# Six units of the split batch kept on chip, fold buffers in four chunks

### Which function is being tuned?

```python
# group norm, 32 groups of 2 channels, per image
m = jnp.mean(g, axis=(2, 3, 4), keepdims=True)
s = jnp.var(g, axis=(2, 3, 4), keepdims=True)
v = ((g - m) / jnp.sqrt(s + 1e-5)).reshape(v.shape)
# 8-bit activations with ONE scale for the whole tensor, ternary weights
xc = jnp.clip(v, -8.0, 8.0)
sx = jnp.maximum(jnp.max(jnp.abs(xc)), 1e-8) / 127.0
xq = jnp.clip(jnp.round(xc / sx), -127.0, 127.0) * sx
sw = jnp.maximum(jnp.mean(jnp.abs(w), axis=(1, 2, 3), keepdims=True), 1e-8)
wq = jnp.clip(jnp.round(w / sw), -1.0, 1.0) * sw
out = x + conv_1x1(xq, wq)
```

### What was edited?

- The two fold buffers of 128 x 1024, which filled a slot of their own, become four chunks of 128 x 256 that lie beside the statistics. A unit is folded in four adds of 256 columns, not two of 512, and a half in two, not one. Each add waits until the chunk that was in its buffer four chunks ago is summed.
- For the room, the columns of statistics are held for two groups of units at a time, and closed in six groups (`CLOSED`), not three. The unit means turn in four columns, the identity is made again after the last fold.
- The freed slot and one of the ring keep two more units of SPLIT: `KEPT` is 6. 10 units are loaded again, 5 early and 5 late, where 12 were, 7 early and 5 late. The own units of WHOLE start behind stream unit 153, not 149, and the last of them is loaded and reduced behind the eighth half.

The core of the diff:

```diff
@@ -25,8 +25,7 @@
 P = 128
 UNIT = 2048
 FOLD = 256
-PAIRS = 2
-ADDED = UNIT // (2 * PAIRS)
+CHUNKS = 4
 BANK = 512
 SLOTS = 27
 PIECE = 1024
@@ -34,17 +33,18 @@
 HALVED = 4
 BEHIND = 2
 PRODUCT_BUFS = 4
-KEPT = 4
-FOLD_SLOT_TURN = 5
+KEPT = 6
 SPLIT_EVERY = 8
 SPLIT_FROM = 16
 WHOLE_EVERY = 4
-WHOLE_FROM = 149
-CLOSED = (140, 180)
+WHOLE_FROM = 153
+WHOLE_BEHIND_HALF = (7,)
+CLOSED = (40, 80, 120, 160, 198)
+MEANS = 4
 HALF = UNIT // 2
 HALF_FOLD = FOLD // 2
 HALVED_UNITS = 8
-STATS = 135
+STATS = 134
 PITCH = UNIT + 256
 GROUPS_NORM = 32
 GN_EPS = 1e-5
...
-    FOLD_SLOT = SLOTS - 1
-    RING = FOLD_SLOT - UNITS_OF - KEPT
-    LATE = UNITS_OF - KEPT - RING - 1
+    RING = SLOTS - UNITS_OF - KEPT
+    LATE = UNITS_OF - KEPT - RING
...
+    for k, m in enumerate(WHOLE_BEHIND_HALF):
+        assert m % 2 == 1
+        own_after["own", WHOLE, UNITS_OF - len(WHOLE_BEHIND_HALF) + k] = UNITS + m
     items = []
     for n in range(UNITS):
         items.append(("stream", n))
         items += [item for item, at in own_after.items() if at == n]
-    items += [("half", UNITS + m) for m in range(HALVES)]
+    for n in range(UNITS, N):
+        items.append(("half", n))
+        items += [item for item, at in own_after.items() if at == n]
...
-    closings = [(None, SPLIT), closings[0], closings[1], (None, WHOLE), closings[2]]
+    starts, stops = (0,) + CLOSED, CLOSED + (N,)
+    GROUP = max(stop - start for start, stop in zip(starts, stops))
+    assert len(stops) % 2 == 0
+    closings = [(start, stop, None) for start, stop in zip(starts, stops)]
+    closed_after = {closing: closing[1] + 1 for closing in closings}
+    for t in (SPLIT, WHOLE):
+        closed_after[ended[t], ended[t], t] = ended[t] + 3
+    closings = sorted(closed_after, key=lambda closing: closed_after[closing])
     peaks_after = {ended[t] + 3: t for t in (SPLIT, WHOLE)}
     std_after = {ended[t] + 6: t for t in (SPLIT, WHOLE)}
...
 
     again = [("again", j) for j in range(UNITS_OF - KEPT)]
-    turn.insert(FOLD_SLOT_TURN, FOLD_SLOT)
     early, late = again[:len(turn)], again[len(turn):]
     for item in early:
         place(item, turn.pop(0))
...
-        levels = sb("levels", [P, LEVEL_BUFS, PIECE], I16)
-        ints = levels[:, :, :].bitcast(BF16)
-        before_levels = levels[:, :, :].rearrange("p b f -> p (b f)").bitcast(F32)
-
-        fold_space = slots[:, FOLD_SLOT, :]
-        SETUP_SLOT = FOLD_SLOT - 1
+        LEVELS = LEVEL_BUFS * PIECE // 2
+        STREAM_ROOM = CHUNKS * FOLD + 2 * P + 4 * GROUP + len(CLOSED) + 2 * OWN_BATCHES + MEANS
+        space = sb("levels", [P, max(LEVELS, STREAM_ROOM)])
+        levels = space[:, 0:LEVELS].bitcast(I16).rearrange("p (b f) -> p b f", b=LEVEL_BUFS)
+        ints = space[:, 0:LEVELS].bitcast(BF16).rearrange("p (b f) -> p b f", b=LEVEL_BUFS)
+
+        SETUP_SLOT = SLOTS - 1
         setup_space = slots[:, SETUP_SLOT, :]
...
-        stage1, small, fold_room = carve(before_levels), carve(setup_space), carve(fold_space)
-
-
-
-        folded = [fold_room(PAIRS * ADDED) for b in range(2)]
-
-
-        OWN = slice(N, N + OWN_BATCHES)
-        COLS = N + OWN_BATCHES
-        LATE_COLS = closings[-1][0]
-        neg_means = stage1(COLS)
-        square_sums = stage1(COLS)
-        peaks = stage1(COLS + 2)
-        var_eps = stage1(COLS)
+        stage1, small = carve(space[:, :]), carve(setup_space)
+
+
+
+        folded = [stage1(FOLD) for b in range(CHUNKS)]
+
+
+        square_sums = stage1(2 * GROUP)
+        all_peaks = stage1(2 * GROUP + OWN_BATCHES + len(CLOSED))
+        unit_means = stage1(MEANS)
+        own_means = stage1(OWN_BATCHES)
+
...
@@ -321,10 +349,7 @@
 
                     sp.wait_ge(w_lhsT_ready, 1)
                     sp.wait_ge(matrices_ready, 2)
-                if slot_of[item] == FOLD_SLOT:
-
-                    sp.wait_ge(item_summed, len(items))
-                elif old is not None and old[0] == "half":
+                if old is not None and old[0] == "half":
 
                     sp.wait_ge(squared, squared_at[old])
                 elif old is not None:
@@ -332,7 +357,7 @@
                     sp.wait_ge(reduced, reduced_at[old])
                     if old[0] == "own":
                         sp.wait_ge(squared, squared_at[old])
-                        sp.wait_ge(item_summed, at_item[old] + 1)
+                        sp.wait_ge(chunk_summed, summed_at[old])
 
             for item in items:
                 if item[0] == "own":
...
-                    pool.tensor_tensor(folded[i % 2][:, to:to + ADDED], held(item)[:, a:a + ADDED],
-                                       held(item)[:, b:b + ADDED], ALU.add).then_inc(pair_folded, 1)
+                for f in range(chunks_of(item)):
+                    if chunk >= CHUNKS:
+
+                        pool.wait_ge(chunk_summed, chunk - CHUNKS + 1)
+                    a, b = 2 * f * FOLD, (2 * f + 1) * FOLD
+                    pool.tensor_tensor(folded[chunk % CHUNKS], held(item)[:, a:a + FOLD],
+                                       held(item)[:, b:b + FOLD], ALU.add).then_inc(chunk_folded, 1)
+                    chunk += 1
+
+            pool.wait_ge(chunk_summed, chunk)
+            pool.memset(late_ident, 0.0).then_inc(late_cleared, 1)
+            pool.wait_ge(late_cleared, 1)
+            pool.affine_select(out=late_ident, in_=late_ident, compare_op=ALU.not_equal, fill=1.0, base=0,
+                               pattern=[[-1, P]], channel_multiplier=1).then_inc(late_ident_ready, 1)
 
         @block.scalar
...
             def own_squares(t, j):
                 act.wait_ge(*load_of(("own", t, j)))
...
+                at = own_after["own", t, j]
+                if at >= UNITS:
+
+                    act.wait_ge(reduced, reduced_at["half", at])
                 nc.scalar.activation(squares_junk, held(("own", t, j)), ACT.Square, bias=neg_shift[:, t:t + 1],
...
                                              accum_out=neg_rest[:, t:t + 1]).then_inc(rest_ready, 1)
                         act.wait_ge(rest_ready, t + 1)
-                        own_col = slice(N + t, N + t + 1)
-                        nc.scalar.activation(neg_means[:, own_col], neg_shift[:, t:t + 1], ACT.Identity,
+                        nc.scalar.activation(own_means[:, t:t + 1], neg_shift[:, t:t + 1], ACT.Identity,
                                              scale=1.0 / FIRST_OF, bias=neg_rest[:, t:t + 1]).then_inc(own_mean_ready, 1)
                         act.wait_ge(own_mean_ready, t + 1)
                         nc.scalar.activation(shift_sq[:, t:t + 1], neg_shift[:, t:t + 1], ACT.Square, scale=-1.0,
-                                             bias=neg_means[:, own_col]).then_inc(own_shift_ready, 1)
+                                             bias=own_means[:, t:t + 1]).then_inc(own_shift_ready, 1)
                     continue
                 n = item[1]
-                col = slice(n, n + 1)
+                col = col_of(n)
                 if item[0] == "half":
 
                     act.wait_ge(half_mean_ready, n - UNITS + 1)
-                    if n < UNITS + 2:
-
-                        act.wait_ge(squared, squared_at["own", WHOLE, UNITS_OF - 1])
-                    else:
+                    before = max(squared_at[item] for item, at in own_after.items() if at < n)
+                    act.wait_ge(squared, before)
+                    if n >= UNITS + 2:
 
                         act.wait_ge(reduced, reduced_at["half", n - 2])
...
@@ -653,35 +691,33 @@
                     if n >= UNITS + 2:
 
                         pe.wait_ge(half_mean_ready, n - UNITS - 1)
-                if item[0] == "half":
-
-                    pairs += 1
-                    pe.wait_ge(pair_folded, pairs)
-                    for at in range(0, ADDED, HALF_FOLD):
-                        mm = pe.matmul(to[:, 0:HALF_FOLD], neg_mean_half.broadcast_to([P, P]),
-                                       folded[i % 2][:, at:at + HALF_FOLD], start=at == 0, stop=at + HALF_FOLD == ADDED)
-                else:
-                    for f in range(PAIRS):
-
-                        pairs += 1
-                        pe.wait_ge(pair_folded, pairs)
-                        for at in range(f * ADDED, (f + 1) * ADDED, FOLD):
-                            mm = pe.matmul(to, sums, folded[i % 2][:, at:at + FOLD],
-                                           start=opens and at == 0, stop=closes and at + FOLD == PAIRS * ADDED)
-                mm.then_inc(item_summed, 1)
+                for f in range(chunks_of(item)):
+                    first, last = f == 0, f + 1 == chunks_of(item)
+                    part = folded[chunk % CHUNKS]
+                    chunk += 1
+                    pe.wait_ge(chunk_folded, chunk)
+                    if item[0] == "half":
+                        for at in range(0, FOLD, HALF_FOLD):
+                            mm = pe.matmul(to[:, 0:HALF_FOLD], neg_mean_half.broadcast_to([P, P]), part[:, at:at + HALF_FOLD],
```

(79 more changed lines are left out.)

66 lines of the change are left out of this document (28 added, 38 removed).

### What does the profiler show before the change?

The page is one execution under the profiler, slowest core; times in us unless marked ns, Lnnn a source line. Parts: engine busy times, 40 slices in busy tenths (PEclk is TensorE's granted clock), DMA queues, the critical chain, the costliest instruction groups (busy, mean ns, idle before and its releaser), DMA issues.

```text
span 937.6 us, 9864 instructions; the slowest of 8 cores (932.0 to 937.6 us)
## 1 busy us (share of the span) xinstructions
PE 635.7 (68%) x2255; PEld 368.9 (39%) x2255; DVE 760.2 (81%) x485; ACT 720.3 (77%) x1052; POOL 641.3 (68%) x528
## 2 busy tenths in 40 slices
PE   3877777676767777776777676777767677466660
PEld 2544444444444444444444444444444446200000
DVE  2888888778787887888787798988898889899990
ACT  2979778788778888787888787878787888777860
POOL 4988788787878878888787888877887787200000
PEclk9999999999999999999999999999999999755555
DMA  8999999999999999999999999999999999999998
GB/s 275 345 341 335 339 345 342 326 344 341 344 328 345 343 339 333 343 344 340 335 342 348 325 343 347 343 326 344 341 344 333 341 313 332 342 313 351 349 350 297
DMA packets 45144, 315.26 MB, mean 336 GB/s; under 512 B 5152, under 2 KB 5152, under 8 KB 8224
## 3 DMA queue, kind: packets, MB, share of 16 engines
q1 hardware_dynamic: 44928, 314.59, 98.7%
q10 hardware_dynamic: 160, 0.03, 0.0%
HBM read 281.05 MB, written 33.55 MB: 336 GB/s over the span
## 4 chain that ended last, share of the span: by engine, by line
DMA 34%; SPq 33%; DVE 13%; issue 8%; ACT 4%; PE 3%; POOL 2%; DVEq 0%; ACTq 0%; POOLq 0%
SPq L343 33%; DMA slots<-others 30%; DVE slots L623 7%; DVE levels L570 4%; DMA slots<-own 3%; PE product L669 2%; ACT slots L473 2%; POOL slots L399 2%; ACT product L465 1%; DVE levels L614 1%; DVE stats L587 1%; PE product L708 1%; ACT product L470 1%; ACT levels L498 0%; DVE levels L581 0%
## 5 line engine op out<-in xcount | busy, mean ns | idle before, releaser
L399 POOL TENSOR_TENSOR slots<-slots 128x512 f32<-128x512 f32 x512 | 639.4, 1271 | 159.6 <-DMA slots<-others 123.6
L669 PE MATMUL product<-slots,levels 128*128 128x256 f32 x1984 | 549.2, 401 | 214.3 <-POOL slots L399 179.7
L570 DVE TENSOR_REDUCE levels<-slots 128x1 f32<-128x2048 f32 x216 | 489.9, 2283 | 135.2 <-ACT slots L473 134.3
L669 PEld LDWEIGHTS product<-slots,levels 128*128 128x128 f32 x1984 | 340.4, 191 | 421.7 <-issue 394.0
L473 ACT ACTIVATE slots<-slots,levels 128x2048 f32<-128x2048 f32 x216 | 432.6, 2003 | 21.1 <-ACT product L470 1.5
L470 ACT ACTIVATE product<-product 128x256 f32<-128x256 f32 x216 | 79.3, 367 | 129.4 <-PE product L669 128.0
L587 DVE TENSOR_REDUCE stats<-slots 128x1 f32<-128x2048 f32 x64 | 145.5, 2276 | 0.0
L498 ACT ACTIVATE levels<-slots,stats 128x1024 int16<-128x1024 f32 (+1 forms) x66 | 79.4, 1213 | 18.4 <-PE product L708 17.2
L708 PE MATMUL product<-levels,w_lhsT 128*128 128x512 bf16 x128 | 65.0, 607 | 37.6 <-DVE levels L614 37.5
L623 DVE SCALAR_TENSOR_TENSOR slots<-product,stats,slots 128x1024 f32<-128x1024 f32 (+1 forms) x66 | 82.4, 1249 | 1.1 <-PE product L708 0.6
L426 ACT ACTIVATE product<-slots,stats 128x2048 f32<-128x2048 f32 x32 | 62.5, 1954 | 0.5 <-ACT product L435 0.2
(11 more groups left out here) (71 smaller groups left out, 40.7 us busy)
## 6 DMA issues: line engine op xcount, KB each, us to landing
slots<-others SPq DMA_DIRECT2D x216, 1024.0 KB, 33.4
slots<-own SPq DMA_DIRECT2D x44, 1024.0 KB, 32.8
out<-slots SPq DMA_DIRECT2D x28, 1024.0 KB, 25.1
slots<-halves SPq DMA_DIRECT2D x16, 512.0 KB, 8.9
out<-slots SPq DMA_DIRECT2D x8, 512.0 KB, 6.7
slots<-weight ACTq DMA_DIRECT2D x2, 16.0 KB, 7.9
```

What stands on the lines that cost most here:

```text
L399: pool.tensor_tensor(folded[i % 2][:, to:to + ADDED], held(item)[:, a:a + ADDED], held(item)[:, b:b + ADDED], ALU.add).then_inc(pair_folde ...
L570: nc.vector.tensor_reduce(peaks[:, n:n + 1], held(item) if n < UNITS else half_squares[n % 2], AX_X, ALU.max).then_inc(reduced, 1)
L669: mm = pe.matmul(to, sums, folded[i % 2][:, at:at + FOLD], start=opens and at == 0, stop=closes and at + FOLD == PAIRS * ADDED)
```

### How long did it take before?

| | before |
|---|---|
| median of 3 runs | 942.75 us (939.93 to 943.03) |
| the profiled execution | 939.19 us, span of its slowest core 937.6 us |
| spans of the 8 cores | 932.0 to 937.6 us |
| DVE, ACT, POOL, PE busy | 81%, 77%, 68%, 68% |
| DMA | 315.26 MB, 336 GB/s over the span; mean busy share 0.9 or more in 38 of 40 slices |
| DMA share and GB/s from 200 to 300 us | 1.00, 340 |
| HBM read, written | 281.05 MB, 33.55 MB |
| last combining instruction of VectorE ends | about 913 us |

### Did it help?

Slower: a run takes 0.8% more time than it did.

The changed kernel takes 949.48 us (948.23 to 949.67), the kernel before took 942.89 us in the same session: a ratio of 1.008, 95% interval 1.0068 to 1.0093 (the two medians alone give 1.0070). It is slower by 0.7 to 0.8%, although it reads 2 MB less.

The account below looks back on a forecast made before the run. The prediction took the transfers to bound the kernel: 942.75 us, minus 6 us for two reloads, plus 3 us for a later first store, gives 939.8, say 939.5 us, 8 times in 10 between 934.5 and 945.5.

Parts of the forecast that it names:

- plus 3 us for a later first store: Between halves and first store: the own unit's reductions and closing operations, less its transfer time, delay that store about 3 us.
- Two early reloads less are worth 6.0 us: Early reloads between the stages: 2 MB fewer at 350 GB/s remove 6.0 us, all that the change removes.
- With 5 MB the hole before the first store is just covered, so only a late store opens an idle stretch: Between last half and first store: a hole of 14.9 us, 5.1 MB at 340 GB/s, which 5 MB of reloads just covers.
- GpSimd stays just under the transfers: Folds in the stream: four adds of 730 ns, 2.9 us a unit against 3.1 us per arrival, costing nothing.
- The way in which the time was to reach 960 us: Folds on GpSimd: adds of 800 ns need 3.2 us a unit, about 960 us; called the most likely way to be slower.
- The milder way to a slower kernel, a ring too shallow in the halves: Ring of slots during the halves: too shallow, it idles the transfers 8 us, giving 945 us; no chance of its own.

### Why was the prediction wrong?

The forecast was 939.5 us, between 934.5 and 945.5, with 0.50 on faster. The kernel took 949.48 us, 0.7 to 0.8% more than before. The forecast was a sum: minus 6 us for two reloads, plus 3 us for a later first store. The 6 us were not there, the delay was about twice its term, and two things that had no term in it, the chunks and the shallower ring with two more units kept, came with a cost as well.

**The main cause of the slowdown is the own unit behind the eighth half.** This is 1 MB of the core's own image that used to be read in the stream and is now read and reduced in the middle of the 16 halves. The prediction saw the place and mis-sized it: it counted 4.5 us of VectorE's reductions, less 3 us of transfer time, plus 1.5 us of closing operations, and put the first store 3 us later. With that move made alone in the kernel before, the kernel took 947.31 us against 941.11 us, a ratio of 1.0062 (1.0045 to 1.0079), and from its first store to the end it took 119.4 us, against 119.3 us in the profile of before: so the first store came about 6 us later, not 3. With the move alone undone in the changed kernel, the ratio was 1.0038 (1.0024 to 1.0052) in place of 1.0080. (The profiles have the first store 9.9 us later, at 825.7 against 815.8 us, but the one of before is an execution 3.7 us faster than its median.)

What the sum had wrong shows in the stretch from the first to the last square of a half: 22.9 us before, 33.1 us changed, 32.5 us with the move alone, 24.9 us with the move undone. The transfer that moves among the halves gives back about 3 us (an estimate from 1 MB at 340 GB/s), as forecast, since the halves begin earlier; but the stretch grows by 10.2 us, not by 6. The halves are a loop through GpSimd, TensorE, VectorE and ScalarE with two PSUM buffers and a fixed order on each engine, in which each step waits for the one before. One full-size item ahead of half nine stopped it twice, for 7.0 to 8.7 us and for 4.0 us, where one step takes 1.5. With the unit's reductions cut to 8 columns the stretch lost 2.3 us of its 10.2, with its squares cut as well 3.8. So the reductions, which the sum had counted, are the smaller part. The squares, which it named and gave no time, stood in the chain for 1.5 us. The other 6.4 us are the unit's load, its fold, the small closing operations and the waits for them, and no run separates these.

**Two early reloads less are worth 6.0 us: this failed outright.** With two of the seven early reloads cut to 8 columns in the kernel before, and nothing else changed, the ratio was 0.9996 (0.9984 to 1.0008). The reading behind the step was that transfers near a share of 1, with 24 us of them behind the last combining, must set the end, and so any reload taken away must shorten it. But the second stage took 118 to 120 us from its first store in every profiled kernel, as the median of the cores, with 10 or with 12 reloads. VectorE combines 1 MB in about 3.05 us, 344 GB/s, no faster than the 350 GB/s at which it can be stored, and the late reloads go out 21.2 us after the first store whatever came before. An early reload that is left over at the first store only fills time in which VectorE hasn't yet made the stores: the 20 us behind the first store held 5 us of idle transfers with the two cut, and cost nothing. A later first store moves the end by its full delay. That the transfers bound the rest of the stage is not refuted: they are full from 20 us behind the first store on. The Trainium skill, in "Perfetto Trace Analysis", section "Optimization Strategy", says that kernels can have several regimes in which the most contended engine changes. The traces agree: with the two reloads cut, the windows from 830 to 845 us, right behind the first store at 825.2 us, have VectorE busy for 5.00 of 5 us and the transfers at shares of 0.69 to 0.88. This seam should have been costed by itself.

**With 5 MB the hole before the first store is just covered, so only a late store opens an idle stretch: half right.** With two early reloads cut and the first store not delayed by a longer stretch of halves, the 15 us before the first store held 0.3 to 1.0 us of idle transfers, so the hole was covered. But the idle stretch opened right behind the first store, for 4.8 to 5.2 us, without a late store. In the changed kernel the late store added its own: the shares were 0.77, 0.55, 0.82, 0.49 and 0.33 from 805 to 830 us.

**GpSimd stays just under the transfers: right in its size.** The short add was estimated at 730 ns and measured 730 ns. "Costs nothing" was a little too kind: with the chunks and the new statistics alone the kernel took 942.11 us against 941.11 us, a ratio of 1.0013 (1.0002 to 1.0023). The way in which the time was to reach 960 us, an add of 800 ns, did not happen.

**The milder way to a slower kernel, a ring too shallow in the halves, is partly there.** Keeping six units rather than four, with the chunks in both and the own unit in the stream, took 944.59 us against 942.11 us, where the reloads saved were to give 6 us. The ring's depth (5 slots against 7) and the own units' places, four stream units later, change together there, and no run separates them, so the cause of these 2.5 us stays open. The transfers between 700 and 760 us dip more with the shallow ring: to a share of 0.87 on one core, the slowest of its run, and 0.96 to 0.99 on the others, against 0.99 or 1.00 on all cores with the chunks alone.

The parts, on one chip: 1.0 us for the chunks, 2.5 us for the two units kept with the shallower ring, and 6.2 us for the own unit's place when it is moved alone. Together they would be 9.7 us, more than the loss of 6.6 us, so they overlap: with the other parts already there, the move adds about 4 us (1.0080 less 1.0038). Why it adds less there is not shown. The gain that was to pay for them was zero.

### What carries over to other kernels?

Before pricing fewer transferred bytes, ask what the freed transfer time would be filled with, at the place where these bytes move: if the work behind them isn't ready, a saved transfer becomes an idle one, even where the transfers are full for the rest of the stage. An item put into a tight loop of several engines costs its waits in every engine's program order, so follow its fold, its sum and its shared buffers through one turn of the loop rather than adding up its work. And when a stage takes the same time from its first output in two traces, the start of that output is the term to forecast.

### What did the hardware show?

- Two sizes of GpSimd's f32 add, 1271 ns for 512 columns and 730 ns for 256, give 2.11 ns a column and 189 ns fixed. By these an add of 2048 columns would take 4.52 us, an estimate; the Trainium skill, in "GPSIMD Engine Reference", section "3.1 Elementwise — side-by-side cycle accounting", has 4497 ns for one. No run here has an add of that size.
- TensorE's busy time rose from 635.7 to 755.7 us, though the 1984 matmuls of the sums are the same in number and shape and their mean duration went only from 401 to 419 ns. In the kernel before two followed each wait for GpSimd, and they overlap; now each comes alone behind its own chunk. This cost little: with the chunks alone TensorE was busy for 751.5 us, and the kernel took 1.0 us more in all. The Trainium skill says in "Perfetto Trace Analysis", section "Identifying the Most-Contended Engine", that the busy share of matmuls is no good measure, because pipelined ones look smaller in a trace; these two traces agree.
- The granted clock of TensorE fell from 1.00 to 0.50, its level of 1.2 GHz, between 803 and 804 us on the slowest core of the changed kernel. TensorE had worked with breaks before and stopped at 803.03 us for the second gap in the halves. The clock stayed there through 4.57 us of waiting and rose to 1.00 again between 813 and 814 us, after TensorE had been busy without a break from 808 us. In the kernel before it was 1.00 from 795 to 805 us, where the halves ran on without a gap. The lower clock didn't slow the halves behind the gap: their squares followed each other at 1.33 to 1.70 us, against 1.33 and 1.64 us ahead of it.
